# Two graph layers on 4096 nodes: one chunk's neighbours scattered into a copy of A, and 28 of 48 last-product blocks multiplied in split form

**Profiler page.** One profiled execution on the slowest core, in us unless ns is written; L12 is line 12 of the kernel. 1 busy time (PEld: TensorE's weight loads), 2 busy tenths in 40 slices (PEclk: granted clock), 3 DMA queues, 4 the chain that ended last, 5 costly groups with the idle time before them and its releaser, 6 DMA issues. The chain is left out here.

```text
span 898.3 us, 9291 instructions
## 1 busy us (share of the span) xinstructions
PE 853.0 (95%) x3109; PEld 559.7 (62%) x3109; DVE 653.5 (73%) x746; ACT 477.2 (53%) x663; POOL 337.1 (38%) x403
## 2 busy tenths in 40 slices
PE   5999999999999978999798899999999999999994
PEld 2445656767778757777576667777776444444442
DVE  6788988999899977899569999999999400111112
ACT  4321241443435365787699999999996022222222
POOL 4322021120202010000413555565456477777773
PEclk9999999999999999999999999999999999999997
DMA  9877666556473776887843547777787979999982
GB/s 330 318 285 252 249 228 238 205 211 233 147 268 130 263 268 257 328 305 289 296 161 110 190 152 243 211 225 226 222 231 197 305 270 342 335 338 359 352 317 61
DMA packets 55663, 223.38 MB, mean 249 GB/s; under 512 B 7616, under 2 KB 16704, under 8 KB 36672
## 3 DMA queue, kind: packets, MB, share of 16 engines
q1 hardware_dynamic: 43456, 207.63, 65.6%
q0 software_dynamic: 6784, 12.60, 5.2%
q10 hardware_dynamic: 5376, 2.56, 1.0%
HBM read 185.01 MB, written 37.75 MB: 248 GB/s over the span
## 5 line engine op out<-in xcount | busy, mean ns | idle before, releaser
L672 ACT ACTIVATE a_hi<-ring 128x2048 fp32r<-128x2048 f32 x64 | 122.3, 1913 | 130.7 <-PE psum L435 78.4
L414 PE MATMUL psum<-ring,h 128*128 128x512 f32 x384 | 167.1, 592 | 0.0
L894 DVE TENSOR_TENSOR a_lo<-ring,a_hi 128x2048 fp32r<-128x2048 f32 x64 | 147.0, 2301 | 17.5 <-ACT a_hi L672 17.0
L1320 POOL DMA_INDIRECT gathered<-scaled_features,idx_now x128 | 124.2, 970 | 43.8 <-issue 37.5
L747 ACT ACTIVATE rows<-psum,neg_sq 128x1024 f32<-128x1024 f32 x128 | 139.2, 1103 | 1.8 <-PE psum L535 1.4
L888 DVE TENSOR_TENSOR acc<-acc,ring 128x2048 f32<-128x2048 f32 x56 | 129.8, 2318 | 0.6
L414 PE MATMUL psum<-ring,feat_a 128*128 128x512 f32 x288 | 128.7, 599 | 0.0
L414 PEld LDWEIGHTS psum<-ring,h 128*128 128x128 f32 x384 | 72.0, 190 | 86.1 <-issue 86.1
L1222 POOL TENSOR_TENSOR pow_out<-pow_in,neg_half 128x8 f32<-128x8 f32 x8 | 29.0, 3627 | 242.9 <-DVE pow_in L945 242.9
L426 PE MATMUL psum<-a_hi,feat_b_hi 128*128 128x512 f32 x256 | 105.1, 411 | 4.2 <-ACT a_hi L672 2.3
L755 ACT ACTIVATE psum<-z_half 128x1024 f32<-128x1024 f32 x96 | 98.7, 1029 | 13.9 <-PE psum L547 2.5
(11 more groups left out here) (144 smaller groups left out, 1126.6 us busy)
## 6 DMA issues: line engine op xcount, KB each, us to landing
ring<-in_at SPq DMA_DIRECT2D x148, 1024.0 KB, 4.9
early_tiles<-in_at SPq DMA_DIRECT2D x32, 512.0 KB, 5.8
rows_a<-rows SPq DMA_DIRECT2D x32, 512.0 KB, 3.8
rows_b<-rows SPq DMA_DIRECT2D x32, 512.0 KB, 3.6
x_sb<-in_x SPq DMA_DIRECT2D x8, 256.0 KB, 8.3
scaled_features<-h POOLq DMA_DIRECT2D x8, 256.0 KB, 2.9
gathered<-scaled_features,idx_now POOLq DMA_INDIRECT x128, 5.1
out<-out_sb ACTq DMA_DIRECT2D x8, 256.0 KB, 6.3
```

The costliest lines, as they stand in the source:

```text
L414: last = nc.tensor.matmul(psum[:, bank, :], feat[:, s * K + k, :], slot(n)[:, k, :], start=(first and k == 0), stop=(final and k == K - 1))
L672: nc.scalar.activation(a_parts2[0][:, m % 2], slot(n), ACT.Copy).then_inc(hi_ready, 1)
L894: return nc.vector.tensor_tensor(a_parts2[1][:, m % 2], slot(n), a_parts2[0][:, m % 2].bitcast(F32), ALU.subtract)
L1320: nc.gpsimd.indirect_dma_start(out=gathered[at][:, m, :], out_offset=None, in_=u_d, in_offset=bass.IndirectOffsetOnAxis(ap=idx_now[:, at, ...
```

**Starting point.**

| what | before |
|---|---|
| median of three runs | 900.68 us (900.67 to 904.14) |
| the profiled execution, its own time | 900.24 us |
| span of its trace | 898.3 us |
| TensorE matmul busy | 853.0 us (95%) |
| VectorE busy | 653.5 us (73%) |
| ScalarE busy | 477.2 us (53%) |
| GpSimd busy | 337.1 us (38%) |

**Computes.**

```python
def _L1_gnn_ref(x, A, W1, b1, W2, b2, sigma, k):
    def _lap_mul(A, x):
        d = 1.0 / jnp.sqrt(jnp.sum(A, axis=-1))
        return d[:, None] * (A @ (d[:, None] * x))
    z = _lap_mul(A, x) @ W1 + b1
    z = jax.nn.leaky_relu(z, negative_slope=0.1)
    sq = jnp.sum(z * z, axis=-1)
    d2 = sq[:, None] + sq[None, :] - 2.0 * (z @ z.T)
    d2 = jnp.maximum(d2, 0.0)
    S = jnp.sqrt(d2 + 1e-10)
    S = jnp.exp(-S / (2.0 * sigma))
    order = jnp.argsort(-S, axis=-1)
    ranks = jnp.argsort(order, axis=-1)
    S = jnp.where(ranks < k, S, 0.0)
    A2 = S + A
    out = _lap_mul(A2, x) @ W2 + b2
    return out

h = jnp.maximum(_layernorm(x, axis=-1), 0.0)
x = x + _L0_gnn_ref(L0_gnn_t, h, adj, L0_gnn_alpha, L0_gnn_W, L0_gnn_b)
h = jnp.maximum(_layernorm(x, axis=-1), 0.0)
x = x + _L1_gnn_ref(h, adj, L1_gnn_W1, L1_gnn_b1, L1_gnn_W2, L1_gnn_b2, 1, 4)
```

**Patch.**

- The order of the chunks in the third product turns by one (1, 2, ..., 7, 0). Chunks 1 and 2 are made during the search.
- Chunk 0 gets its neighbour term another way: its eight blocks of A are copied in DRAM during the first product, and 16 indirect DMAs with an addition scatter the similarities into the copy during the search. Its ring loads read the copy, so only seven chunks (112 indirect DMAs) are gathered.
- 28 of the 48 blocks are split into a rounded part and a remainder (fp32r): 12 matmuls of 128x512 in the one-pass form in place of 4 in f32. For 20 of them ScalarE writes the rounded part a second time into PSUM, tile by tile, and VectorE subtracts from there; eight (DIRECT) are subtracted from SBUF.
- A ring slot whose block is split is free after the subtraction.
- VectorE alone makes the weighted sum of the gathered rows, and TensorE adds it onto the product's own bank by a matmul with the identity (fold), at places given by FINISH; the last chunk's tail goes in two parts.
- The last group's roots, degrees and scaling go in two halves, the numbering of its neighbours comes after them, and the ring loads from the seventh block of the third product on wait for the last store of the scaled features. The numbering on GpSimd has fewer steps that wait for each other.

```diff
-STREAM_BANKS = 3
-TURN_FIRST = 13
-TURN_STEP = 6
+ADDED = 1
+FINISH = ((0, 13), (1, 20), (2, 26), (3, 33), (4, 40), (5, 46), (7, 48), (6, 50))
+SPLIT_FROM, SPLIT_STEP = 4, 2
+DIRECT = (9, 21, 33, 43, 44, 45, 46, 47)
+NEAR_BEFORE = (6, 5, 3, 2)
+COPY_FROM, COPY_STEP = 25, 2
+ADD_LATER = 3
...
+    LAST_ORDER = [(m + ADDED) % CHUNKS for m in range(CHUNKS)]
+    THIRD = [(c, g) for c in LAST_ORDER[EARLY:] for g in range(GROUPS)]
+    NEARS = CHUNKS - ADDED
     BLOCKS = FIRST + SECOND + THIRD
     SECOND_AT, THIRD_AT = len(FIRST), len(FIRST) + len(SECOND)
     twice = [n < SECOND_AT and s < r for n, (r, s) in enumerate(BLOCKS)]
     split = {n: m for m, n in enumerate(n for n in range(THIRD_AT) if n >= SECOND_AT or twice[n])}
+    SPLIT3 = [e for e in range(SPLIT_FROM, len(THIRD)) if (e - SPLIT_FROM) % SPLIT_STEP == 0 or e in DIRECT]
+    split3 = {THIRD_AT + e: m for m, e in enumerate(SPLIT3)}
...
+        a_parts3 = [region(f"a3_{x}", o, [P, 2, K, CHUNK], F32R) for x, o in (("hi", 0), ("lo", 16))]
+        u_hi = region("u_hi", 64, [P, TILES, P], F32R)
+        u_lo = region("u_lo", 80, [P, TILES, P], F32R)
+        gathered = [region(f"gathered{s}", o, [P, K * NEAR, P]) for s, o in enumerate((32, 40, 48))]
+        near_sum = region("near_sum", 56, [P, 2, K, P])
+        out_sb = region("out_sb", 96, [P, ROW_SLOTS, K, P])
...
+                    if before in split3:
+                        sp.wait_ge(lo3_ready, (split3[before] + 1) * K)
+                    elif before >= THIRD_AT or (before < SECOND_AT and not twice[before]):
                         sp.wait_ge(pe_blocks, before + 1)
                     if before < THIRD_AT:
                         sp.wait_ge(dve_blocks, before + 1)
                 r, s = BLOCKS[n]
-                sp.dma_start(slot(n).rearrange("p k n -> p (k n)"), at_d[r, s]).then_inc(load_done[n % SLOTS], DMA)
+                plus = n >= THIRD_AT and r < ADDED
+                if plus and s == 0:
+                    sp.wait_ge(added[r], K * NEAR * DMA)
+                of = sum_blocks if plus else at_d
+                sp.dma_start(slot(n).rearrange("p k n -> p (k n)"), of[r, s]).then_inc(load_done[n % SLOTS], DMA)
+            def copy(m):
+                c, g = divmod(m, GROUPS)
+                sp.dma_start(sum_blocks[c, g], at_d[c, g]).then_inc(copied[c], DMA)
...
+            copies = 0
             for n in range(GROUPS // 2, THIRD_AT + SLOTS):
                 load(n)
+                if n >= COPY_FROM and (n - COPY_FROM) % COPY_STEP == 0 and copies < ADDED * GROUPS:
+                    copy(copies)
+                    copies += 1
...
             for n in range(THIRD_AT + SLOTS, THIRD_AT + GROUPS):
+                if n == THIRD_AT + SLOTS + 2:
+                    sp.wait_ge(u_last, 2 * DMA)
                 load(n)
...
+            def fold(m, k):
+                pe.wait_ge(near_ready, m * K + k + 1)
+                return nc.tensor.matmul(psum[:, bank_of(m), cut(k)], near_sum[:, m % 2, k, :], ident[:, :],
+                                        start=False, stop=True, skip_group_check=True)
+            def fold_chunk(m):
                 for k in range(K):
-                    last = nc.tensor.transpose(ps_near[:, k * P:(k + 1) * P], near_sum[:, c % 2, k, :], ident[:, :])
-                last.then_inc(near_psum, 1)
-            def weigh3(c):
-                pe.wait_ge(y3_ready, c + 2)
-                weights(c + 2 * CHUNKS, w2).then_inc(w_ready, 1)
+                    last = fold(m, k)
+                last.then_inc(folded, 1)
+            def weigh(f, k, part=0):
+                return nc.tensor.matmul(ps_out(f + part)[:, cut(k)], prod3(f)[:, cut(k)], w2[:, :], start=True, stop=True)
+            def weigh_chunk(f):
+                pe.wait_ge(prod_ready, done3(f))
+                if f >= 2:
+                    pe.wait_ge(w3_used, done3(f - 2))
+                for k in range(K):
+                    last = weigh(f, k)
+                last.then_inc(w3_ready, 1)
...
-            for i, (c, g) in enumerate(THIRD):
-                if c == EARLY:
+            for e, (c, g) in enumerate(THIRD):
+                n = THIRD_AT + e
+                m = EARLY + e // GROUPS
+                if m == EARLY:
                     if g == GROUPS - 1:
-                        for e in range(TILES - K, TILES):
-                            early_product(e)
+                        for t in range(TILES - K, TILES):
+                            early_product(t)
                     pe.wait_ge(feat_c_ready, g + 1)
-                if g == 0 and c >= EARLY + STREAM_BANKS:
-                    pe.wait_ge(y_kept, c - STREAM_BANKS + 1)
-                plain(THIRD_AT + i, h1, BANK_STREAM + (c - EARLY) % STREAM_BANKS, g == 0, g == GROUPS - 1)
-                done += 1
-                m, past = divmod(done - TURN_FIRST, TURN_STEP)
-                if m >= 0 and past == 0:
-                    turn_near(m)
-                if m >= 0 and past == 2:
-                    weigh3(m)
-            turned, weighed = ((done - TURN_FIRST - late) // TURN_STEP + 1 for late in (0, 2))
-            for m in range(weighed, CHUNKS):
-                if m >= turned:
-                    turn_near(m)
-                weigh3(m)
+                if g == 0 and m >= YS:
+                    pe.wait_ge(prod_ready, done3(m - YS))
+                if n in split3:
+                    in_parts(n, ((bank_of(m), u_hi_at, u_lo_at, g == 0, g == GROUPS - 1),))
+                else:
+                    plain(n, h1, bank_of(m), g == 0, g == GROUPS - 1)
+                for f, (at_place, after) in enumerate(FINISH[:LAST]):
+                    if e + 1 == after and at_place < NEARS:
+                        fold_chunk(at_place)
+                    if e + 1 == after + 2:
+                        weigh_chunk(f)
+            weigh_chunk(LAST - 1)
+            pe.wait_ge(w3_used, done3(LAST - 2))
+            for part, ks in enumerate(PARTS):
+                for k in ks:
+                    last = fold(FINISH[LAST][0], k)
+                last.then_inc(folded, 1)
+                pe.wait_ge(prod_ready, done3(LAST, part))
+                if part == 1:
+                    pe.wait_ge(w3_used, done3(LAST - 1))
+                for k in ks:
+                    last = weigh(LAST, k, part)
+                last.then_inc(w3_ready, 1)
...
+            def last_similarities(h):
+                two = slice(2 * h, 2 * h + 2)
+                act.wait_ge(dist_ready, GROUPS + h)
+                nc.scalar.activation(tiles(sim, GROUPS - 1)[:, two], dist[:, two, :], ACT.Exp, scale=-0.5).then_inc(sim_ready, 1)
+            def last_scaled(h):
+                act.wait_ge(d2_ready, GROUPS + h)
+                t = TILES - K + 2 * h
+                for at in (t, t + 1):
+                    last = nc.scalar.activation(h1[:, at, :], h1[:, at, :], ACT.Copy, scale=d2_col[:, at:at + 1])
+                last.then_inc(u_scaled, 1)
+                wait_apart(act, u_scaled, h + 1)
+                act.dma_start(u_tiles[:, t:t + 2, :], h1[:, t:t + 2, :]).then_inc(u_last, DMA)
+            def upper_u(i):
+                act.wait_ge(feat_c_ready, i + 1)
+                nc.scalar.activation(tiles(u_hi, i), tiles(h1, i), ACT.Copy).then_inc(u_hi_ready, 1)
+            def upper3(e):
+                n = THIRD_AT + e
+                upper(n)
+                for k in range(0 if e in DIRECT else K):
+                    part = split3[n] * K + k
+                    if part >= 2:
+                        act.wait_ge(lo3_ready, part - 1)
+                    nc.scalar.activation(psum[:, UPPER_BANKS[part % 2], :].bitcast(F32R), slot(n)[:, k, :], ACT.Copy).then_inc(hi_kept, 1)
...
+            def keep(f):
+                m = FINISH[f][0]
+                if m < NEARS:
+                    act.wait_ge(folded, folds(f))
+                else:
+                    act.wait_ge(pe_blocks, THIRD_AT + (m - EARLY + 1) * GROUPS)
+                if f >= 2:
+                    act.wait_ge(w3_ready, done3(f - 2))
+                nc.scalar.activation(prod3(f)[:, :], psum[:, bank_of(m), :], ACT.Copy).then_inc(prod_ready, 1)
...
+                if i == GROUPS - 1:
+                    dve.drain()
+                    distances(slice(0, 2))
+                    map_near(slice(ADDED * K, TILES - K))
                 whole_row(i * K + 3)
+                if i == GROUPS - 1:
+                    last_degrees(0)
...
+            def map_near(ts):
+                dve.wait_ge(near_found, GROUPS if ts.stop == TILES else GROUPS - 1)
+                nc.vector.tensor_scalar(near_u[:, ts, :], near[:, ts, :], P - 1, 5, ALU.bitwise_and, ALU.logical_shift_left)
+                nc.vector.tensor_scalar(near[:, ts, :], near[:, ts, :], 7, N // P - 1, ALU.logical_shift_right, ALU.bitwise_and)
+                dve.drain()
+                nc.vector.tensor_tensor(near_u[:, ts, :], near_u[:, ts, :], near[:, ts, :], ALU.add).then_inc(near_mapped, 1)
+            def place_parts(i):
```

(155 more changed lines are left out.)

210 lines of the change are left out of this document (111 added, 99 removed).

**Effect.** Run time went down by 1.0%.

The changed kernel takes 893.65 us (median of five runs, 891.81 to 895.37) against 900.68 us before: ratio 0.9900 with a 95% interval of 0.9873 to 0.9927. It is 7.0 us faster; the forecast was 20.7 us, at 880 us. The profiled execution took 891.81 us over a span of 890.0 us.

A forecast was written before the change was run, and what follows sets the result against it. The prediction took TensorE and GpSimd's gather chain to bind the third product together, both shortened about equally. It summed 900.7 - 25.5 (gather chain) + 5 (given back by DMA waits and contention) = 880 us, range 870 to 893 us.

The forecast's parts named there:

- the gathers' chain: GpSimd's gathers, landing and tail to the end: 21 us from 16 fewer gathers plus 4.5 us of shorter steps, 25.5 us saved.
- both chains bind: Third product: TensorE, busy throughout, and the GpSimd gather chain bind together; the change shortens one as much as the other.
- 16 gathers less: GpSimd in the third product: dropping 16 gathers at 1.31 us each, all on the chain, saves 21 us.
- The end of the gathers: GpSimd in the third product: 112 gathers at 1.31 us, starting 4.5 us earlier than 716.4 us.
- TensorE's 22 us: Third product: 28 split blocks at 2.7 us instead of 3.48 us each take 22 us off TensorE.
- What comes back from the DMA engines: Third product: held ring loads and contention among ring, gathers and busier VectorE return about 5 us of the gain.
- The tail: End of the kernel: 11.7 us from the last gather's landing to the end of the span, carried over unchanged.
- The search: Search stage: 16 added scatters and a few small steps cost under 1 us.
- The strongest rival: Third product: busier VectorE and ScalarE slow GpSimd's issues to 1.6 us a gather, near 907 us; chance 0.07 for slower.

**Why the prediction was wrong.**

**Main cause.** The forecast was 880 us and the kernel took 893.65, 7.0 us less than before in place of 20.7. TensorE's stream of blocks (from its first plain matmul of the third product to the first matmul behind its last block) sets the end, not the gathers. So two terms of the sum failed: the gathers' chain was credited with 25.5 us, and 5 us were given back for waits that came to 10.9. The split blocks did take TensorE's work away (28 x 0.71 = 19.9 us), but TensorE then lost an estimated 10.9 us in the stream, where it had lost next to nothing: most of it because ring loads landed too late for the split, the rest mainly because of VectorE. And behind the last block came a tail of 14.15 us (16.2 in the kernel before), of which 3 to 4 us were VectorE's order of work. With the bytes of the third product's ring loads halved and nothing else changed, the kernel took 886.88 us and the stream of blocks 165.4 us in place of 172.4 (175.1 in a second profiled execution of the changed kernel). With three weighted sums moved ahead of the outputs it took 888.18 us, with both 882.74 us.

**That both chains bind, and that 16 gathers less are worth 21 us: wrong.** The prediction read the chain of waits, whose longest part was GpSimd's gathers, and took each of them as 1.31 us of the end. The last gather landed at 886.6 us, TensorE had ended its last block at 882.05, and behind that block ScalarE had the copy and then the scaling of the last rows in its queue; it waited only 0.23 us for the last of them. With the 16 gathers of the last chunk left out, the kernel before took 901.44 us, ratio 0.9992 (0.9977 to 1.0006), and its stream of blocks stayed at 179.7 us. With all 128 gathers at 1.31 us each from 713.8 us on, the last would end at 881.5 us in the changed kernel, past the end of its blocks at 875.85, so the fewer gathers are probably needed for a shorter end; no run shows that, and alone they bought nothing.

**The end of the gathers: right, by two small misses that cancel.** The last one was forecast to end at 858.6 us and did (857.63 + 0.94); the first was issued 1.9 us later than forecast, at 713.8 us, and 112 of them took 144.8 us in place of 146.7. The step that failed is that 2.5 us of landing and 11.7 us of tail were put straight behind it. The blocks ended at 875.85 us, and the end hung on them.

**TensorE's 22 us: the work nearly right, the step from work to time wrong.** Splitting 28 blocks was forecast to take 22 us off TensorE. A plain block measured 3.43 us (the forecast 3.48) and a split one 2.72 (2.7), so it was 19.9 us. Adding the neighbour sums onto the product's bank by f32 matmuls costs 0.89 us a chunk where the turn cost 0.45: 2.6 us over six chunks, a term that was left out. Then the waits: 179.7 us of stream before, less 19.9, plus 2.6, less 0.9 for one W2 group that now stands behind the blocks, plus 10.9 of waiting, is 172.4 us. With one block split in place of 28, the stream was 180.8 us with no waiting and the kernel took 900.5 us. So splitting 27 more blocks bought 8.4 us (5.7 by the second profiled execution) of the 19.2 that it took off TensorE. The Trainium skill, "FP8 and Floating Point Precision", section "TensorE Precision Notes", gives four passes for a true f32 product; the trace agrees roughly: 3.43 / 4 = 0.857 us for a plain matmul of 512 columns against 2.72 / 12 = 0.227 us for one of the rounded form (fp32r), a factor of 3.8.

**What comes back from the DMA engines: the right place, 6 us too small.** The prediction gave back 5 us for the held loads, for contention and for VectorE together; 10.9 us were lost in the first profiled execution and 13.6 in the second. With the loads halved, the DMA share of the stretch from 710 to 860 us fell from 0.93 to 0.65, the landing of a ring load from 7.5 to 4.6 us (median, 800 to 850 us), ScalarE's wait for them from 29 to 14 us, and the stream by 7.0 us. It was not more contention: a ring load of 1 MB landed in 7.8 us in the kernel before and in 8.3 us with one block split, where TensorE waited for none. The landing matters more than before; the likely reason, which no run isolates, is that a block now passes ScalarE (1.9 us) and VectorE (2.3 us, or four parts) ahead of TensorE and is used up sooner, with the same four slots. The Trainium skill, "DMA: Bandwidth & Descriptors", section "Measured (HBM→SBUF, 128 partitions, SWDGE, issued from GpSimd)", has 6.15 us of DMA time for a transfer of 1 MB issued from GpSimd. The ring loads here are issued from SyncE; they took 4.9 us from issue to landing in the median over the whole kernel and 7.5 from 800 to 850 us, and the measurement decides. Whether late landing came from the bytes moved in total or from the four slots alone is not told apart by halving the bytes, since that eases both. A ring with more slots was not tried.

**The tail: its new order left out.** The prediction carried over 11.7 us of tail behind the last landing. What counts is the tail behind the last block, 16.2 us before and 14.15 us in the changed kernel. There VectorE makes the whole weighted sum, 1.5 us for each of four tiles, and its queue holds them behind outputs that wait for the last block. With three of the sums ahead the tail was 10.1 us and the kernel about 5 us faster (4.4 us by the ratios, 5.2 by the times). With the loads halved as well the same move took 3.1 us off the tail, 14.2 to 11.1. The tails of 10.1 and 11.1 us have the same order of work, and the 1 us between them is TensorE's clock, which falls at some point of the tail: three matmuls with W2 took 0.94 us where it had not fallen yet and 1.65 us where it had.

**The search.** Its 16 scatters and small steps were put at under 1 us: the stream of blocks began at 703.4 us where it had begun at 702.4, and over the profiled runs of the changed kernel and its variants at 702.3 to 705.3 us, and with the 16 gathers left out of the kernel before at 704.0 us. No cost can be read from that.

**The strongest rival, 907 us by slower gathers,** did not come: 112 gathers took 144.8 us, 1.29 us each, with VectorE at 99 of 150 us busy. Its mechanism is real but small. With one block split and VectorE busy for 45 of 150 us the last gather was issued at 852.4 us in place of 857.6, and 4.4 of these 5.2 us sit in three gathers of 2.1 to 2.8 us in place of 0.94, each issued while VectorE subtracted a whole block in SBUF. They lay off the path that set the end.

**The account.** Stream 179.7 to 172.4 us (-7.3), tail 16.2 to 14.15 us (-2.1), start of the stream +1.0: 8.4 us, against spans of 898.3 and 890.0 us. Carried through on TensorE's stream alone, the prediction's own terms give 900.7 - 22 + 5 = 883.7 us; the other 3.7 us of the forecast came from the gathers. From there, 2.1 us less taken off TensorE's work, 1.7 for the neighbour sums net of the moved W2 group, 5.9 of waiting, 1.0 of later start and 2.1 off the tail make 892.3 us; the profiled execution took 891.81. Of the 13.7 us missing to the forecast, the moved sums and the halved loads give back 10.7 together; that this ends near 880 us is no sign that the forecast's sum was right. What stays beyond that was not followed further; TensorE's stream still held 3.8 us of waits with both edits (165.3 us against 161.5).

**What to carry to other kernels.**

When the last link of a chain of waits ends within a few us of another engine's last work, shortening the one buys nothing until the other is shortened too: write down where each engine's last piece ends, what stands in each queue behind it, and how long the last link was waited for (here 0.23 us). Work taken off a saturated engine by a pipeline of other engines comes back as time only as far as the inputs land that much earlier; here 19.2 us of matmul work gave 8.4 us with the DMA engines at 0.93 to 0.97, and some 7 us more when half the bytes were loaded. An engine's queue in the tail is worth a look of its own: three short sums ahead of one chunk's outputs, which wait for the last matmuls, gave 4.4 to 5.2 us, about 1 us of it by TensorE's clock.

**What the runs showed of the hardware.**

The gathers slowed little under a load that was expected to slow them: 1.30 us from one to the next with 28 blocks split (VectorE busy 99 of 150 us), 1.25 us with one block split (45 of 150 us). Most of the difference lies in three of 112 gathers, which took 2.1 to 2.8 us in place of 0.94; each was issued during one of VectorE's subtractions of a whole block with both inputs in SBUF. The kernel before had 1.31 us a gather with VectorE busy 20 of 150 us, but GpSimd also copied the indices of each chunk between gathers there, so its pace is not comparable.

A ring load of 1 MB landed in a median of 7.5 us from 800 to 850 us, and one of half that size in 4.6 us, beside the same gathers, whose landing fell from 5.7 to 3.0 us.

In the tail, where TensorE was idle about half of the time, its granted clock fell from the upper level (2.4 GHz) to the lower one (1.2 GHz) from 4 to 8 us after the last block in five profiled executions of the changed kernel and its variants. Three 128x128 matmuls in f32 took 1.65 us at the lower level and 0.94 us at the upper one.
